# Cross-attention and routed experts: the query from half-precision parts of x that DMA turns

### What is the reference?

```python
C_q = layernorm(x) @ Wq_d            # 1024 -> 128; layernorm over the row, no gain or bias
C_kv = ctx @ Wkv_d                   # 1024 -> 64
CqWqk = (C_q @ W_qk).reshape(b, n, 16, 64)
scores = einsum('bnhl,bkl->bhnk', CqWqk, C_kv) / sqrt(64)
attn = softmax(scores)
V_up = (C_kv @ Wv_u).reshape(b, nkv, 16, 64)
x = x + einsum('bhnk,bkhd->bnhd', attn, V_up).reshape(b, n, 1024)
# then a layernorm of the new x, top-1 routing over 8 experts of rank 16, and
x = x + expert_output(layernorm(x))
```

### Which lines change?

From batch 2 on, x is split as it lies: ScalarE makes `x_hi`, GpSimd `x_lo` (no mean taken off, no scale), and two DMA transposes turn them. The query is 24 half-precision products of these with `wq_hi` and `wq_lo`, the parts of 32 times the query weights less their column means; taking the mean off the weights gives what taking it off x gave. The row scale of the layernorm, r, is computed by GpSimd, spread by a TensorE transpose of a broadcast column, copied by ScalarE to `r_bc`, and VectorE multiplies the query in PSUM by it. Batches 0 and 1 keep the old path. The weights are prepared once (`query_means`, `query_weights`). Steps are moved within the lists of TensorE, VectorE, ScalarE, GpSimd and the DMA issues, the query has its own half of bank M from batch 2 on, and some buffers of the preparation now share memory with others.

```diff
         # sync engine, per iteration
+            def turn_x(b, parts, ready, turned, arrived):
+                if live(b) and b >= 2:
+                    sp.wait_ge(ready, b - 1)
+                    if b >= 4:
+                        sp.wait_ge(q_mm, b - 1)
+                    sp.dma_start_transpose(turned[:, b % 2, :, :], parts[:, b % 2, :]).then_inc(arrived[b % 2], 16)
...
+                if i != 3:
+                    turn_x_lo(i - 1)
                 turn_hi(i)
                 store(i - 5)
+                if i == 2:
+                    turn_x_hi(2)
+                    turn_x_lo(2)
                 turn_lo(i)
+                if i != 2:
+                    turn_x_hi(i)
         # GpSimd
-            def normal_x(b):
...
+            def scale_x(b):
+                if live(b) and b >= 2:
+                    pool.wait_ge(x_stat, b + 1)
+                    wait(pool, r_mm, b - 2)
+                    part, stat = ln[:, 0, :], mv[:, b % 2, :]
+                    nc.gpsimd.tensor_scalar(part[:, 1:2], stat[:, 1:2], 1.0, EPS, ALU.mult, ALU.add).then_inc(x_ln, 1)
+                    pool.wait_ge(x_ln, 6 + b - 1)
+                    nc.gpsimd.tensor_tensor(part[:, 2:3], part[:, 1:2], powers[:, 0:1], ALU.pow).then_inc(r_ready, 1)
+
+            def x_low(b):
+                if live(b) and b >= 2:
+                    pool.wait_ge(xhi_ready, b - 1)
+                    if b >= 4:
+                        pool.wait_ge(xTlo_in[b % 2], 16 * (b // 2 - 1))
+                    nc.gpsimd.tensor_tensor(x_lo[:, b % 2, :], x_sb[:, b % RING, :], x_hi[:, b % 2, :],
+                                            ALU.subtract).then_inc(xlo_ready, 1)
+
+            def query_weights():
+                pool.wait_ge(wqhi_ready, 1)
+                nc.gpsimd.tensor_tensor(wq_lo[:], wq_c, wq_hi[:], ALU.subtract).then_inc(wqlo_ready, 1)
...
                 p_low(i - 3, 0)
                 p_low(i - 3, 1)
+                x_low(i - 1)
                 if i == 3:
+                    query_weights()
                     expert_weights_low()
-                if i != 2:
-                    normal_x(i - 1)
+                scale_x(i - 1)
         # VectorE
+            def q_scaled(b):
+                if live(b) and b >= 2:
+                    dve.wait_ge(q_mm, b + 1)
+                    dve.wait_ge(rbc_ready, b - 1)
+                    nc.vector.tensor_tensor(q_bank(b), M[:, 0:P], r_bc[:], ALU.mult).then_inc(qs_ready, 1)
...
+            def query_weights():
+                dve.wait_ge(wq_mm, 1)
+                nc.vector.scalar_tensor_tensor(wq_c, wq, QS, S[:, 2 * P:3 * P].unsqueeze(1).broadcast_to([P, C, LQ]),
+                                               ALU.mult, ALU.subtract).then_inc(wqc_ready, 1)
...
                 maximum(i - 2, 0)
+                k_low(i - 2)
                 g_low(i - 2, 1)
...
                 v_low(i - 2, 0)
-                v_low(i - 2, 1)
...
                 routed(i - 4)
+                q_scaled(i - 1)
                 q_low(i - 1)
+                if i != 2:
+                    v_low(i - 2, 1)
...
                 y_turned_low(i - 3, 0)
+                w_low(i - 4)
                 x_statistics(i)
...
-                w_low(i - 4)
                 y_turned_low(i - 3, 1)
                 g_low(i - 1, 0)
-                k_low(i - 1)
         # ScalarE
+            def x_high(b):
+                if live(b) and b >= 2:
+                    arrived(act, x_in, b, RING)
+                    if b >= 4:
+                        act.wait_ge(xThi_in[b % 2], 16 * (b // 2 - 1))
+                    nc.scalar.activation(x_hi[:, b % 2, :], x_sb[:, b % RING, :], ACT.Copy).then_inc(xhi_ready, 1)
+
+            def row_scale(b):
+                if live(b) and b >= 2:
+                    act.wait_ge(r_mm, b - 1)
+                    wait(act, qs_ready, b - 2)
+                    nc.scalar.activation(r_bc[:], T[:, 0, 0:P], ACT.Copy, scale=1.0 / QS).then_inc(rbc_ready, 1)
...
                 y_variance(i - 5)
+                row_scale(i - 2)
...
-                    x_turned(i - 2, 0)
-                    x_turned(i - 2, 1)
...
+                if i > 3:
+                    x_high(i - 1)
                     exp_full(i - 3, 0)
                     v_high(i - 3, 0)
+                    v_high(i - 3, 1)
                     exp_full(i - 3, 1)
                     exp_high(i - 3, 0)
-                    v_high(i - 3, 1)
...
                 q_high(i - 2)
...
-                y_turned_high(i - 4, 0)
                 if i != 3:
                     exp_high(i - 3, 1)
+                y_turned_high(i - 4, 0)
+                w_high(i - 5)
                 exp_full(i - 3, 2)
-                w_high(i - 5)
+                k_twice(i - 2)
                 exp_full(i - 3, 3)
-                k_twice(i - 2)
                 y_turned_high(i - 4, 1)
                 g_high(i - 2, 0)
                 k_high(i - 2)
+                exp_high(i - 3, 2)
+                if i > 3:
+                    exp_high(i - 3, 3)
+                g_high(i - 2, 1)
                 if i > 2:
                     c_high(i)
-                exp_high(i - 3, 2)
-                g_high(i - 2, 1)
         # TensorE
+            def queries_of_parts(b):
+                if live(b):
+                    if b == 2:
+                        pe.wait_ge(wqlo_ready, 1)
+                    pe.wait_ge(xThi_in[b % 2], 16 * (b // 2))
+                    pe.wait_ge(xTlo_in[b % 2], 16 * (b // 2))
+                    pe.wait_ge(om_ready, b - 1)
+                    for c in range(C):
+                        nc.tensor.matmul(M[:, 0:P], wq_hi[:, c, :], xT_hi[:, b % 2, c, :], start=(c == 0), stop=False)
+                        nc.tensor.matmul(M[:, 0:P], wq_hi[:, c, :], xT_lo[:, b % 2, c, :], start=False, stop=False)
+                        last = nc.tensor.matmul(M[:, 0:P], wq_lo[:, c, :], xT_hi[:, b % 2, c, :], start=False,
+                                                stop=(c == C - 1))
+                    last.then_inc(q_mm, 1)
+
+            def query_means():
+                pe.wait_ge(consts, 1 + 1 + 2 + NX + 4)
+                for c in range(C):
+                    last = nc.tensor.matmul(S[:, 2 * P:3 * P], mean_q[:], wq[:, c, :], start=(c == 0), stop=(c == C - 1))
+                last.then_inc(wq_mm, 1)
+
+            def row_scale(b):
+                if live(b) and b >= 2:
+                    pe.wait_ge(r_ready, b - 1)
+                    freed(0, (out_ready2, b - 4), (glo_ready2, b - 1))
+                    nc.tensor.transpose(T[:, 0, 0:P], ln[:, 0, 2:3].broadcast_to([P, P]), ident[:]).then_inc(r_mm, 1)
...
                 heads(i - 1, 0)
-                outputs(i - 2, 0)
                 keys_turned(i - 1)
                 if i == 1:
                     heads(0, 1)
                 experts(i - 3, 0)
+                outputs(i - 2, 0)
                 maxima(i - 1, 0)
...
+                maxima_turned(i - 1)
                 outputs(i - 2, 2)
-                maxima_turned(i - 1)
...
                     outputs(i - 2, 3, slice(0, 2))
-                    x_transposes(i, 0)
                     outputs(i - 2, 3, slice(2, 4))
-                    x_transposes(i, 1)
...
+                    row_scale(i)
                     scores(i - 1, 0)
```

More of the change, by code:

```diff
@@ L46, in xattn_ffn_kernel @@
     AS = 64.0
+    QS = 32.0
     SOFT = 1.0 / (WS * L ** 0.5)
@@ L60, in sem @@
             return stack.enter_context(nc.semaphore(name))
-        wq = sb("wq", [P, C, LQ], f32)
         wkv_f = sb("wkv_f", [P, C, L], f32)
@@ L71, in xattn_ffn_kernel @@
         wv_st = sb("wv_st", [P, E], f16)
-        a_f = sb("a_f", [P, E], f32)
         r_f = sb("r_f", [NX, E], f32)
@@ L78, in xattn_ffn_kernel @@
         mean = sb("mean", [P, P], f32)
-        b_f = sb("b_f", [P, NX, C, R], f32)
-        b_p = sb("b_p", [P, C, NX, R], f32)
         b_hi = sb("b_hi", [P, E], f16)
@@ L89, in xattn_ffn_kernel @@
         c_sb = sb("c_sb", [P, RING, E], f32)
-        xn = sb("xn", [P, 2, E], f32)
-        xT = sb("xT", [P, C, P], f32)
         c_hi = sb("c_hi", [P, 2, E], f16)
@@ L123, in xattn_ffn_kernel @@
         o_out = sb("o_out", [P, 2, E], f32)
+        x_hi = sb("x_hi", [P, 2, E], f16)
+        x_lo = sb("x_lo", [P, 2, E], f16)
+        xT_hi = sb("xT_hi", [P, 2, C, P], f16)
+        xT_lo = sb("xT_lo", [P, 2, C, P], f16)
+        wq_hi = sb("wq_hi", [P, C, LQ], f16)
+        wq_lo = sb("wq_lo", [P, C, LQ], f16)
+        mean_q = sb("mean_q", [P, P], f32)
+        r_bc = sb("r_bc", [P, P], f32)
+        wq = y_sb[:, 0, :].rearrange("p (c n) -> p c n", n=LQ)
+        wq_c = y_sb[:, 1, :].rearrange("p (c n) -> p c n", n=LQ)
+        xT = y_sb[:, 2, :].rearrange("p (c t) -> p c t", t=P)
+        b_f = y_sb[:, 3, :].rearrange("p (e c r) -> p e c r", e=NX, r=R)
+        b_p = o_sb[:, 0, :].rearrange("p (c e r) -> p c e r", c=C, r=R)
+        a_f = o_sb[:, 1, :]
+        xn = o_out
         bn = sb("bn", [P, 2, 6], f32)
@@ L152, in xattn_ffn_kernel @@
```

(109 more changed lines are left out.)

### Where does the old version spend its time?

One profiled execution on the slowest core, in us unless ns is written; L12 is line 12 of the kernel. 1 busy time (PEld: TensorE's weight loads), 2 busy tenths in 40 slices (PEclk: granted clock), 3 DMA queues, 4 the chain that ended last, 5 costly groups with the idle time before them and its releaser, 6 DMA issues.

```text
span 260.6 us, 9088 instructions
## 1 busy us (share of the span) xinstructions
PE 244.4 (94%) x3428; PEld 193.8 (74%) x3428; DVE 208.4 (80%) x415; ACT 196.5 (75%) x413; POOL 195.6 (75%) x231
## 2 busy tenths in 40 slices
PE   7868979999999999999999999999999999999873
PEld 7855857877787868788787878787877878775651
DVE  2394776788798888888897979888888979779984
ACT  1658768797897969696978879696969696886651
POOL 7348399988878788889888787888898888555152
PEclk9999999999999999999999999999999999999999
DMA  7999118944458655362744644553827340102005
GB/s 243 330 289 253 70 32 163 232 121 139 123 186 120 186 135 191 87 209 72 177 151 125 198 128 165 150 177 101 218 49 202 45 121 6 80 3 84 2 22 222
DMA packets 42363, 36.54 MB, mean 140 GB/s; under 512 B 33608, under 2 KB 35656, under 8 KB 42320
## 3 DMA queue, kind: packets, MB, share of 16 engines
q1 hardware_dynamic: 42320, 35.95, 50.4%
HBM read 19.69 MB, written 8.39 MB: 108 GB/s over the span
## 4 chain that ended last, share of the span: by engine, by line
PE 82%; DVE 6%; ACT 4%; POOL 3%; issue 3%; DVEq 0%; POOLq 0%; ACTq 0%
PE M L957 10%; PE T L1090 5%; PE T L935 5%; PE D L1041 4%; PE D L1008 3%; PE S L1106 3%; PE T L991 3%; PE T L1026 3%; PE S L1108 3%; PE S L1107 3%; PE O L1208 3%; PE D L1050 3%; PE T L993 2%; PE T L992 2%; PE D L1043 2%
## 5 line engine op out<-in xcount | busy, mean ns | idle before, releaser
L378 POOL TENSOR_TENSOR p_lo<-prob,p_hi 128x512 f16<-128x512 f32 x60 | 69.3, 1157 | 13.2 <-ACT p_hi L764 12.6
L489 DVE TENSOR_REDUCE nmax<-D 128x8 f32<-128x1024 f32 x32 | 39.1, 1223 | 2.4 <-PE D L1008 0.6
L385 POOL TENSOR_TENSOR y_sb<-x_sb,o_sb 128x512 f32<-128x512 f32 x30 | 37.9, 1284 | 2.5 <-DVE o_sb L529 2.3
L764 ACT ACTIVATE p_hi<-prob 128x512 f16<-128x512 f32 x64 | 39.7, 627 | 0.0
L758 ACT ACTIVATE prob<-D 128x512 f32<-128x512 f32 x64 | 37.7, 598 | 1.4 <-PE D L1050 1.4
L479 DVE TENSOR_TENSOR v_lo<-T,v_hi 128x512 f16<-128x512 f32 x32 | 22.0, 693 | 17.2 <-ACT v_hi L745 15.6
L957 PEld LDWEIGHTS M<-xT,wq 128*128 128x128 f32 x256 | 30.9, 192 | 3.0 <-issue 1.0
L957 PE MATMUL M<-xT,wq 128*128 128x128 f32 x256 | 31.2, 275 | 0.8 <-ACT xT L712 0.8
L371 POOL TENSOR_TENSOR c_lo<-c_sb,c_hi 128x1024 f16<-128x1024 f32 x15 | 32.0, 2137 | 0.0
L1077 PE MATMUL O<-v_hi,p_hi 128*128 128x65 f16 x224 | 27.2, 194 | 0.8 <-POOL p_lo L378 0.4
L1078 PE MATMUL O<-v_lo,p_hi 128*128 128x65 f16 x224 | 27.3, 193 | 0.0
(11 more groups left out here) (169 smaller groups left out, 800.2 us busy)
## 6 DMA issues: line engine op xcount, KB each, us to landing
x_sb<-in_x_dram SPq DMA_DIRECT2D x16, 512.0 KB, 3.5
c_sb<-in_ctx_dram SPq DMA_DIRECT2D x16, 512.0 KB, 4.6
out_dram<-o_out SPq DMA_DIRECT2D x15, 512.0 KB, 2.9
wq<-in_L_xattn_Wq_d_dram SPq DMA_DIRECT2D x1, 512.0 KB, 6.0
wqk_f<-in_L_xattn_W_qk_dram SPq DMA_DIRECT2D x1, 512.0 KB, 7.3
wv_f<-in_L_xattn_Wv_u_dram SPq DMA_DIRECT2D x2, 256.0 KB, 8.0
a_f<-in_L_ffn_A_dram SPq DMA_DIRECT2D x1, 512.0 KB
b_f<-in_L_ffn_Bw_dram SPq DMA_DIRECT2D x1, 512.0 KB, 10.4
```

Of the source, the lines that this page charges most:

```text
L378: nc.gpsimd.tensor_tensor(p_lo[:, g, :], prob[:, g, :], p_hi[:, g, :], ALU.subtract).then_inc(plo_ready4, 1)
L385: nc.gpsimd.tensor_tensor(y_sb[:, b % RING, half(k)], x_sb[:, b % RING, half(k)], o_sb[:, b % 2, half(k)], ALU.add).then_inc(y_ready2, 1)
L489: nc.vector.tensor_reduce(nmax[:, :, G4 * j:G4 * j + G4], D[:].rearrange("p z (h t) -> p z h t", t=P), AX.X, ALU.max, negate=True).then_in ...
L764: nc.scalar.activation(p_hi[:, g, :], prob[:, g, :], ACT.Copy).then_inc(phi_ready4, 1)
```

### How fast was the old version?

| | |
|---|---|
| time, median of 3 runs | 262.82 us (261.17 to 263.23) |
| time of the profiled execution | 262.48 us, its span 260.6 us |
| TensorE busy | 244.4 us (94% of the span) |
| VectorE busy | 208.4 us (80%) |
| ScalarE busy | 196.5 us (75%) |
| GpSimd busy | 195.6 us (75%) |
| DMA, mean share of 16 engines | 50.4% for the kernel's queue |
| granted TensorE clock | 0.998 |

### What was expected?

The prediction took TensorE, busy 15.50 of 15.50 us, as the limit, with waits for the other engines holding the new batch at about 13.4 us. Sum: 262.8 - 11.9 + 2 = 253 us, range 246.5 to 259.5.

### Did it help?

New time over old: 0.9628, so faster.

The kernel takes 252.75 us (252.47 to 253.27, four runs) against 262.26 us before in the same comparison: ratio 0.9628, 95% interval 0.9599 to 0.9658, 9.5 us less. The forecast was 253 us, between 246.5 and 259.5.

What follows compares the result with a forecast made beforehand.

Steps and rivals of the forecast that it cites:

- The saving on TensorE: TensorE per batch: 2.76 us of transposes and query passes removed, about 1.4 and 0.12 us added, so 1.2 us less, 13.0 us.
- Two thirds of it kept: Mid-run batches: TensorE begins waiting for engines nearly as busy, so the batch falls from 14.25 only to about 13.4 us.
- GpSimd's 12.86 us: GpSimd per batch: from 11.91 us, drops the normalisation (1.194 us), adds the low half of x (2.139 us), giving 12.86 us.
- Fourteen batches with the saving: Whole run: fourteen batches take the new path and save 0.85 us each, 11.9 us together.
- 2 us lost to the preparation: Before batch 2: preparing weights, a 1.8 us mean product on TensorE and one pass per other engine, gives back some 2 us.
- The way to the slower side: Every batch: low half, two DMA transposes, row scale and scaling delay head products over 1.2 us; about 268 us; slower chance 0.09.

### Why was the prediction right?

The time was forecast at 253 us and came to 252.75. The source of the gain was right; the reason given for keeping two thirds of it was right only in part, and the 2 us that the sum takes off came out near for another reason than the one given.

**What made the kernel faster.** TensorE was saturated before (14.26 us busy of a batch of 14.26), and the change took 1.2 to 1.3 us of its work out of every batch from the third on. The batch fell from 14.25 to 13.45 us, in twelve batches 9.6 us; the kernel from 262.26 to 252.75 us. When filler products and transposes of 1.34 us a batch were put back on TensorE, with all else as after the change, the batch was 14.42 us and the kernel 266.06 us. So TensorE's time is the source of the gain, and the new order of the steps is its condition: the new query in the old order took 268.11 us.

**The saving on TensorE, forecast at about 1.2 us a batch.** Right. The 24 half-precision products take 1.34 us from the first to the end of the last (135.81 to 137.15), against 1.78 us for the eight single-precision products, and the row scale's transpose 0.14 us against about 1 us for the transposes of x. That makes 1.28 us less. Eight single-precision products took 1.78 us, 0.222 us each, four times the 0.056 us of a half-precision one; three half-precision products in place of one therefore save a quarter here. The Trainium skill, FP8 and Floating Point Precision, section TensorE Precision Notes, says that true FP32 takes four passes through the array; the trace agrees, 0.222 to 0.056.

**Two thirds of it kept, because the other engines can't follow.** The size was right, 0.80 us of about 1.25, and the reason only in part. The forecast took it from the busy times: TensorE at 13.0 us, GpSimd at 12.86 and VectorE at 12.7, with ScalarE at 12.2. The busy times of the others came out a little lower (GpSimd 12.73, VectorE 12.34, ScalarE 11.52 of 13.45 us), and in the runs it was a wait between them that counted and not a load. Without x_lo and its DMA transpose GpSimd had 10.68 us a batch and the DMA share fell to 0.76, and the batch stayed at 13.45 us.

What holds TensorE is one chain: TensorE makes the values, ScalarE their high part v_hi, VectorE their low part v_lo, and only then may the transposes of y have the PSUM bank. The 24 products of the query run beside this chain and end 0.34 us before it. With a third of them left out the kernel took 252.30 us, the same, and the wait for v_lo in the trace grew from 0.18 to 0.62 us. The chain is late because of what ScalarE does first. It makes x_hi (1.05 us) where two copies of the turned x stood before (1.07 us), while TensorE, without the transposes, comes to the values sooner: v_hi started 0.04 us after the product that it needs before the change and 0.47 us after it now. With x_hi moved behind v_hi that was 0.04 us again and TensorE's wait vanished. That kernel was slower all the same, 256.05 us, as q_hi then stood behind x_hi and the keys waited for the query. The forecast counted how long each step takes, and not where it stands in the list.

**GpSimd's 12.86 us.** The forecast swapped the normalisation (1.19 us) for x_lo (2.14 us); x_lo took 2.14 us and the batch 12.73. The Trainium skill, GPSIMD Engine Reference, section Engine selection, puts a two-input elementwise operation on GpSimd at about half of VectorE's speed and a one-input one at roughly line rate; in the trace the two-input p_lo of 128x512 takes GpSimd 1.16 us and the two-input v_lo of that size, which reads PSUM, takes VectorE 0.69 us, a ratio of 1.7, so the trace agrees roughly. A one-input operation of 128x1024 takes GpSimd 1.19 us against 2.14 for x_lo, so the second input costs.

**Fourteen batches with the saving, and 2 us lost to the preparation.** The sum holds, the reason for its second term does not. Twelve batches show the full 0.80 us (9.6 us). Up to batch 2 the two kernels are level (its attention output starts at 67.15 us before and 67.02 after), though the queries of batches 2 and 3 had been made the new way by then. At 0.80 us each, an estimate, they should have brought 1.6 us, so about 1.5 us was lost there: 14 x 0.80 - 1.5 = 9.7 us, beside the forecast's 11.9 - 2 = 9.9. The preparation of the weights shows no such cost: its last step ends at 30.36 us, and the attention output of batch 0 starts earlier than before (37.84 against 38.39 us). In this trace the clock makes up the amount. TensorE, busy for only 1.17 us of the 2 from 50 to 52 us because it waited for GpSimd, got a granted clock of 0.57 on average from 52 to 56 us and of 0.50, the lower of its two levels (1.2 and 2.4 GHz), from 53 to 55, where the kernel before had 1.00. The products from the scores to the end of the values took 3.46 us there against 1.96 in the middle of the run, 1.50 us more. That the loss came near the forecast's 2 us is luck, and no run changed this stretch alone.

**The way to the slower side was real.** It was said that the low half, the row scale and the scaling would hold the head products up by more than the saving, and that the kernel would then take about 268 us. With the old order of the steps it is slower, at the scaling: 268.11 us, a batch of 14.75 us, the keys waiting 0.60 us of idle time for q_lo. That the number is the same is chance, as it was not given for the old order. Between the product that makes the query and the keys there are now three steps (scaling, q_hi, q_lo) on two engines instead of two, and in the old order the second half of v, waiting itself for ScalarE, stands ahead of them on VectorE. With the second half of v alone back in its old place on both engines, all else as after the change, the kernel took 266.59 us and the batch 14.57. The forecast gave the changed order no part in the sum; it is a condition of the gain. Alone, in the kernel before, the new order gave 263.48 us against 262.26, nothing.

What stays open is how much more a better place for x_hi could bring: of the two places tried, one makes the transposes of y wait, the other the keys. Of the parts of x_lo and the row scale in the old order's delay no run shows a share, and whether TensorE would keep its clock at the beginning with less work on GpSimd no run tests by itself.

### What carries over to other kernels?

Work taken off a saturated engine is worth its full time only up to the next chain of waits; what a stretch hides can be read from the distance between the end of the work and the start of what follows, and leaving out or adding a little work in that slot tests it at once. A new step in a chain between two engines is paid for by what stands ahead of it in their fixed lists, so a new path and a new order are to be tried together: here the order alone gives nothing (263.48 us against 262.26), the new query alone loses 2.4%, and both give 3.7%. An engine that is busy for 95% of a batch is not thereby the limit: take a step from it and look whether the batch moves.

### What did the runs show of the hardware?

With four DMA transposes of 128x1024 half-precision tiles a batch instead of two, the DMA share in the middle of the run rose from 0.50-0.58 to 0.81-0.93, and leaving one of them out gained nothing (252.29 us). In the list of DMA issues the median from issue to landing is 4.0 us for x_hi and 3.8 us for x_lo, and that of c_lo went from 3.9 to 4.8 us.

A single-precision transpose of 128x128 on TensorE costs 0.90 / 8 = 0.11 us in a row, half of a single-precision product of the same size (0.222 us) and twice a half-precision one (0.056 us).

The granted clock fell after TensorE had been kept waiting: busy for 1.17 of 2.00 us from 50 to 52 us, it had 0.57 of full clock on average from 52 to 56 us, 0.50 from 53 to 55, and there 3.46 us for products that otherwise take 1.96. Other executions had such a dip elsewhere or not here: with the fillers it was 0.70 from 38 to 42 us, and with x_hi moved the clock was 1.00 from 50 to 56 us with TensorE busy for 4.80 of 6.00.
